# Layer-0 experts: the 64-row last tiles of a pair of experts projected alternately into two column halves of TensorE

## What was changed

For each expert only the two 128-row slots are projected in the expert's turn. The 64-row slots of both experts come after them: for each hidden chunk one matmul of expert 0 into columns 0 to 63 of the array (PSUM partitions 0 to 63 of its own bank) and one of expert 1 into columns 64 to 127 (partitions 64 to 127 of its own bank). VectorE adds the bias to these two slots last, and expert 1's rows lie in partitions 64 to 127 of `outr` and are stored from there. The signals between the engines become one for each half.

```diff
-        o_psum, o_r = sig("expert_out_psum", 3), sig("expert_out_r", 3)
+        o_psum, o_r = turns("expert_out_psum", 3), turns("expert_out_r", 3)
+        LAST = CAP - 2 * P
...
-                sp.dma_start(expert_rows[bass.ds(n * CAP + 2 * P, CAP - 2 * P), :], outr[h][0:CAP - 2 * P, 2, :]).then_inc(done, 16)
+                sp.dma_start(expert_rows[bass.ds(n * CAP + 2 * P, LAST), :], outr[h][LAST * h:LAST * (h + 1), 2, :]).then_inc(done, 16)
...
-                    for t, (s0, n) in enumerate(SLOTS):
+                    for t, (s0, n) in enumerate(SLOTS[0:2]):
                         if t == 0:
                             pe.wait_ge(*w2_in(b))
                         for j in range(FT):
                             last = pe.matmul(bank[h][t][0:n, 0:D], hid[h][:, j, s0:s0 + n], w2[h][:, j, :],
                                              start=(j == 0), stop=(j == FT - 1))
-                        last.then_inc(o_psum.sem, 1)
+                        last.then_inc(o_psum.sems[h], 1)
+
+                for j in range(FT):
+                    for b in B:
+                        h = b[1]
+                        last = pe.matmul(bank[h][2][LAST * h:LAST * (h + 1), 0:D], hid[h][:, j, 2 * P:CAP], w2[h][:, j, :],
+                                         start=(j == 0), stop=(j == FT - 1))
+                        if j == FT - 1:
+                            last.then_inc(o_psum.sems[h], 1)
...
-                    for t, (s0, n) in enumerate(SLOTS):
+                    for t in range(2):
                         dve.wait_ge(*o_psum(b, t + 1))
-                        dve.tensor_tensor(outr[h][0:n, t, :], bank[h][t][0:n, 0:D], b2[h][0:n, :], ALU.add).then_inc(o_r.sem, 1)
+                        dve.tensor_tensor(outr[h][:, t, :], bank[h][t][:, 0:D], b2[h][:, :], ALU.add).then_inc(o_r.sems[h], 1)
+                for b in B:
+                    h = b[1]
+                    r = slice(LAST * h, LAST * (h + 1))
+                    dve.wait_ge(*o_psum(b))
+                    dve.tensor_tensor(outr[h][r, 2, :], bank[h][2][r, 0:D], b2[h][r, :], ALU.add).then_inc(o_r.sems[h], 1)
```

## The computation

```python
# layer 0: attention, cross-attention, then 8 experts with cap = 320 rows each
cap = max(1, int(CAP_FACTOR * n / e))                  # 1.25 * 2048 / 8 = 320
buf = jnp.zeros((e, cap, d)).at[e_flat, posc].add(jnp.where(keep[:, None], xf[tok], 0.0))
h   = gelu(einsum('ecd,edf->ecf', buf, w1) + b1[:, None, :])   # 256 -> 1024
out = einsum('ecf,efd->ecd', h, w2) + b2[:, None, :]           # 1024 -> 256
og  = out[e_flat, posc]                                # gathered back, weighted and summed
...
# layer 1: attention with top-k, depooling of a scan over ctx, second mixture of experts
```

## The kernel as it stood

| what | value |
|---|---|
| median of 3 runs | 1183.3 us (1183.19 to 1185.46) |
| the profiled execution's own time | 1188.28 us |
| its span (first to last instruction) | 1186.6 us |
| mean granted TensorE clock over the span | 0.898 |
| TensorE matmul busy | 966.7 us, 81% |
| TensorE weight load busy | 729.3 us, 61% |
| VectorE busy | 768.8 us, 65% |
| ScalarE busy | 466.3 us, 39% |

### Profiler output for the unedited kernel

The page is one execution under the profiler, slowest core; times in us unless marked ns, Lnnn a source line. Parts: engine busy times, 40 slices in busy tenths (PEclk is TensorE's granted clock), DMA queues, the critical chain, the costliest instruction groups (busy, mean ns, idle before and its releaser), DMA issues. The chain is left out here.

```text
span 1186.6 us, 20991 instructions
## 1 busy us (share of the span) xinstructions
PE 966.7 (81%) x7288; PEld 729.3 (61%) x7288; DVE 768.8 (65%) x2913; ACT 466.3 (39%) x1269; POOL 170.6 (14%) x238
## 2 busy tenths in 40 slices
PE   2988988988977519999993877888779877897778
PEld 1767766766765507777772655756558555775557
DVE  1457687686777403414234798669967698679955
ACT  0234334324324114133220455535536355446535
POOL 3010131131131031001002300102010200100010
PEclk9989989997996759999997988988899887998889
DMA  9011311030000044453601100001000100000000
GB/s 319 6 40 53 122 46 37 0 115 18 1 7 7 1 144 147 124 187 96 195 11 48 37 2 2 1 20 37 2 1 1 56 2 1 1 19 2 2 1 18
DMA packets 42283, 57.13 MB, mean 48 GB/s; under 512 B 7186, under 2 KB 35393, under 8 KB 41936
## 3 DMA queue, kind: packets, MB, share of 16 engines
q1 hardware_dynamic: 28624, 31.78, 8.4%
q0 software_dynamic: 5248, 14.69, 4.0%
q10 hardware_dynamic: 8320, 9.48, 2.4%
HBM read 45.97 MB, written 11.53 MB: 48 GB/s over the span
## 5 line engine op out<-in xcount | busy, mean ns | idle before, releaser
L1806 PE MATMUL bank<-xnT_b,l_expert_w 128*128 128x256 f32 x512 | 114.7, 381 | 3.7 <-ACT xnT_b L1579 3.7
L1806 PEld LDWEIGHTS bank<-xnT_b,l_expert_w 128*128 128x128 f32 x512 | 95.8, 190 | 16.9 <-ACT xnT_b L1579 4.7
L1762 PE MATMUL bank<-identf,kept 128*128 128x128 f32 x384 | 73.0, 354 | 25.1 <-DVE kept L1932 25.1
L562 ACT ACTIVATE probs<-bank,nmax 128x256 f32<-128x256 f32 x128 | 59.5, 473 | 82.5 <-DVE nmax L1024 82.5
L1313 PE MATMUL bank<-w,hid 128*128 128x256 f32 (+1 forms) x384 | 85.5, 381 | 0.0
L1616 ACT ACTIVATE exps<-bank,nmax_b 128x256 f32<-128x256 f32 (+7 forms) x256 | 72.9, 397 | 25.6 <-DVE shared L1919 25.5
L1762 PEld LDWEIGHTS bank<-identf,kept 128*128 128x128 f32 x384 | 58.8, 182 | 36.6 <-DVE kept L1932 36.0
L1313 PEld LDWEIGHTS bank<-w,hid 128*128 128x128 f32 (+1 forms) x384 | 65.2, 172 | 19.4 <-issue 4.2
L1579 ACT ACTIVATE shared<-bank 128x512 f32<-128x512 f32 x96 | 55.3, 597 | 53.6 <-PE bank L1762 53.6
L1252 ACT ACTIVATE hid<-bank,b 128x320 f32<-128x320 f32 x64 | 33.7, 527 | 106.2 <-PE bank L1294 106.2
L1932 DVE SCALAR_TENSOR_TENSOR kept<-bank,top,exps 128x256 f32<-128x256 f32 (+7 forms) x256 | 73.1, 364 | 3.6 <-ACT exps L1616 3.6
(11 more groups left out here) (240 smaller groups left out, 1969.3 us busy)
## 6 DMA issues: line engine op xcount, KB each, us to landing
w<-in_L_ffn_w SPq DMA_DIRECT2D x16, 1024.0 KB, 7.5
src<-in_ctxT SPq DMA_DIRECT2D x8, 512.0 KB, 3.4
patch<-in_ctx POOLq DMA_DIRECT2D x8, 512.0 KB, 5.9
slots<-zeros POOLq DMA_DIRECT2D x8, 320.0 KB, 9.2
l_expert_w<-in_L_ffn_expert_wT ACTq DMA_DIRECT2D x1, 2048.0 KB, 10.8
rows<-slots SPq DMA_DIRECT2D x8, 256.0 KB, 5.9
expert_rows<-outr SPq DMA_DIRECT2D x8, 256.0 KB, 2.2
y_dram<-y SPq DMA_DIRECT2D x8, 256.0 KB, 2.4
```

The costliest lines, as they stand in the source:

```text
L562: act.activation(probs[h][:, j, :], bank[h][j // 2][:, (j % 2) * S:(j % 2 + 1) * S], ACT.Exp, bias=nmax[h][:, ch, j:j + 1], scale=XD ** -0 ...
L1762: last = pe.transpose(bank[h][q][:, n * P:(n + 1) * P], kept[h][:, o:o + P], identf[:, :])
L1806: last = pe.matmul(bank[h][e % 3][:, o * S:(o + 1) * S], g["expert_w"][:, k, e * D + o * P:e * D + (o + 1) * P], xnT[h][:, k * S:(k + 1) * ...
```

## Measured

Change in run time: -1.5%.

The changed kernel takes 1166.85 us (median of 4 runs, 1165.28 to 1168.1) against 1183.24 us before (4 runs, 1183.06 to 1185.46): a ratio of 0.9854, 95% interval 0.9838 to 0.9870, or 16.4 us less. The forecast was 1170.6 us, 1168.0 to 1176.0: the direction holds, the size was taken too small; the time lies 1.15 us under the low end.

A forecast was written before the change was run, and what follows sets the result against it. The prediction took TensorE to bound the stage. From 1183.3 us it took off 13.0 us for overlapping column halves and added 0.3 us for the later store: 1170.6 us, range 1168.0 to 1176.0.

The forecast's parts named there:

- a factor of 1.8: 64-row tiles in two column halves: at most 2 to be had, 1.8 taken, 29.3 - 16.3 = 13.0 us saved.
- a later store: End of the stage: expert 0's store goes out with expert 1's, last store some 1.1 us later; 0.3 us taken.
- TensorE bounds the stage: Over the four pairs TensorE is busy 176.65 of 178 us, so time taken from its queue comes off the end.
- The row that the step was read from: Profile row over the four pairs: TensorE busy 176.65 of 178 us at a granted clock of 1.00.
- The two places by which the factor was judged: L797 and L1738, alternating four groups of 32 columns: factors 3.0 (37 against 111 ns) and 2.1 (107 ns a record).
- a record time that was halved: At L797, the 111 ns for a 128-column record, taken as half of 223 ns, against 37 ns.
- the bad case: Halves do not overlap and each of 64 changes of half drains the array, 0.39 us each: 25 us, 1208 us; slower 0.03.

The follow-up runs named there:

- a second series: The changed kernel run once more, unaltered, against the kernel before: 1169.24 us (6 runs), ratio 0.9866 (0.9846 to 0.9887).

## Afterwards

### Why the prediction had the direction right and the size too small

The main cause: the last 64 rows of both experts of a pair now stream through two column halves of TensorE at the same time. With both in the same half and all else as in the change, their 32 records took 7.05 us a pair; in two halves they take 3.61 us. Over four pairs that is 4 x 3.44 = 13.8 us of the 15.2 us by which the four pairs' projections became shorter. With the same half the kernel took 1183.29 us, 0.9990 of the kernel before, within its uncertainty.

What failed in the prediction is the sum of its terms: the overlap was taken at a factor of 1.8 (13.0 us) and gave 13.8 us, the changes of array shape were put at nothing and gave 1.4 us, and 0.3 us were taken off for a later store that cost nothing.

1. That TensorE bounds the stage, so that time taken from its queue comes off the end: right. TensorE is busy without a gap through the projections, and what they lost, 21.30 to 17.51 us, each pair lost: 47.45 to 43.66 us. The bias additions and the loads of the next weights, though later, held up nothing. The row that the step was read from (busy 176.65 of 178 us) begins at 458 us, 20 us behind the experts' first transposes, and so leaves out the first 20 us of the first pair, with 2.49 us in which TensorE waits for rows and a granted clock of 0.50 up to 449.5 us.

2. That the halves overlap by 1.8, since the first and last records stand alone and weight loads may interfere: the overlap was right, the factor too low. It is 7.05 / 3.61 = 1.95. In the trace records start in twos 6 to 7 ns apart, and the next two 209 ns later; alone they start 216 ns apart. The weight loads of 137 ns each hide: in a pair's 3.61 us there are 32 of them, 4.4 us one after another. The two places by which the factor was judged have four groups of 32 columns and gave 2.1, and 3.0 against a record time that was halved and not measured; neither gave the factor for two halves. The term was 13.0 us; measured by itself it is 13.8 us. The Trainium skill's "TensorEngine Tiling (Array Packing)", section "Theoretical Speedup", gives up to 2x for a small dimension of up to 64; the trace agrees, at 1.95.

3. A term was missing: the changes of array shape. Such a change was priced only for the bad case, and not booked as a gain, although the new order has two of them in a pair instead of four. With the last slots in the full 128-column shape and no overlap, a pair took 0.69 us less than before, 0.17 us for each of the four changes; with the new order and the same half, two changes fewer, it took 0.34 us less. Over four pairs that is 1.4 us. The Trainium skill's "TensorEngine Tiling (Array Packing)", "Key Properties", says that a switch of tiling mode drains TensorE. The trace shows what a switch costs here, 144 ns into the 64-column shape and 198 ns back; whether it is a drain it does not show.

4. That the later store at the end of the stage costs 0.3 us: nothing was lost. The last store did leave 1.16 us later behind TensorE's last tile (2.15 instead of 0.99 us behind the start of the depooling), as forecast, but the next stage's first load came 5.19 us behind it in both. The 632.4 us at which the forecast had the earlier store issued is the end of that record; it starts at 631.91 us.

5. The bad case, a drain at each change of half and 1208 us, was refuted: the alternated records start 6 to 7 and 209 ns apart and show no gap. Its price of 0.39 us was misread as well: it is idle time of the weight loads ahead of the depooling, while the matmuls lose 0.20 us there.

The terms put right: 13.8 + 1.4 = 15.2 us, so 1183.2 - 15.2 = 1168.0 us, the very low end of the range that was given. The measured 1166.85 us is 1.2 us lower, and what these 1.2 us are stays open: the first interval (0.9838 to 0.9870) just leaves out the 0.9872 that the projections explain, a second series (0.9846 to 0.9887) holds it, though its medians lie 16.3 us apart as well. In the profiles the first pair's hidden matmuls, which the change does not touch, are 0.87 us shorter in the changed kernel, because the granted clock rose from 0.50 to 1.00 sooner behind their start (a record takes 533 ns at the one and 269 ns at the other). Against the change as its cause speaks that the kernel with the old order and full-width last slots had them 1.26 us shorter; but of the kernel before there is one profile, so it is not decided. The stages ahead end at 438.2 us in that profile and between 429.2 and 437.3 us in the five others, two of the changed kernel (432.2 and 437.3 us) among them, a scatter as wide as the range that was given. Whole times do not settle it either: with the experts' last tiles one after the other the kernel fell by 1.7 us more than its projections explain, with full-width last slots by 0.3 us less. The range was set without that scatter: its low end allowed for hardly more than the full factor of 2.

Alternation matters, though not as strictly as one would think: with the two halves kept and the experts' matmuls one after the other, the tiles took 6.25 us a pair and the kernel 1179.19 us (0.9941, 0.9922 to 0.9960). Only four records of the second expert then started beside the last four of the first.

### To carry to other kernels

Where the last tile of a slot list fills 64 columns of the array, look for such tiles of independent products and alternate them between column halves: on a TensorE that was always busy this gave 1.95 here. Records of other column groups in the same trace can hint at it beforehand: in this kernel's layer 1 four groups of 32 columns, alternated, took 107 ns for each record of 256 columns, against 223 ns in the full array. Count the changes of array shape as well; tiles of one shape put together saved 0.17 us here for each change avoided. Price such a step by stage lengths between fixed points of the queue (47.45 and 43.66 us from the second pair on), which repeated to 0.01 us, and not by whole times, which moved by 9 us between executions of the same kernel.

### What the hardware showed that was not expected

- TensorE did not keep strictly to the program's order across column halves: with eight matmuls of one half followed by eight of the other, four records of the second half started 6 to 58 ns behind records of the first that still had up to three successors to run. The Trainium skill's "TensorE: Matmul & The Clock Gate", Part 3, "The mechanism", calls matmuls strict first-in-first-out in start and end. By that rule one record of overlap (an estimated 0.21 us) would be the most at the border; 0.80 us were measured, so it does not hold here.
- A change from the full array to 64 columns cost 144 ns of TensorE's time, one back 198 ns; a change between the two halves of 64 columns cost nothing that the trace shows.
